# TensorE turns the identity onto itself in three places of an attention opening

## The chip, the core and the metric

The kernel runs on one core of one Trainium2 chip. The metric is the device time of the program in microseconds (us), lower is better: 1204.24 us, the median of 3 runs between 1203.88 and 1205.72. The core has five engines that run their own instruction lists and meet by semaphores: TensorE (PE in the profile; its weight loads are PEld), VectorE (DVE), ScalarE (ACT), GpSimd (POOL) and SyncE (SP), which issues transfers.

## The reference

Two layers, each with its residual and its layer norm, on x of 2 sequences x 1024 rows x 256:

```python
# attention: 16 query heads, 4 key/value heads, 128 wide, causal, rotary positions
q, k, v = x @ Wq, x @ Wk, x @ Wv             # split into heads
q, k = apply_rotary(q), apply_rotary(k)      # t * cos + rotate_half(t) * sin
attn = softmax(where(causal, q @ k.T / sqrt(128), min))
out = ((attn @ v) * head_scale) @ Wo
x = layernorm(x + out)
# soft mixture of 16 experts with 128 slots each
dispatch, combine = softmax over rows and over slots of (x_n @ mu_n)
out = combine @ (gelu(slot_in @ W1 + b1) @ W2 + b2)
x = layernorm(x + out)
```

## The kernel before, in words

The whole program is one launch: attention for both sequences (to some 820 us), then the experts. Products are taken in fp32r, with each operand split into a rounded part and a remainder, and three products of parts (`PARTS`) for one product of the reference. The rounding is ScalarE's, the remainder is a subtraction on VectorE or GpSimd.

The order of the work is written out by `plan_attention` (line 23) as one list of items. Each engine walks the same list and issues its own kinds of items in that order, so an item that waits holds back all later items of its engine. `done[kind]` is a semaphore that counts the finished items of a kind.

The opening, in the order of the plan:

- SyncE loads the identity (`ident`), x (1 MB), the weights of the first key and query, the rotary tables, the weights of v and of the second query (lines 389 to 409).
- `turn_x` (line 479): TensorE waits for x and transposes its 16 tiles of 128 x 128 in two halves with the identity (line 485). ScalarE rounds each half (`xT_hi`, line 655), VectorE makes the remainder (`xT_lo`, line 811).
- GpSimd scales the key's weights and splits all weights (lines 906, 931, 934).
- `first` (line 487, products in line 496): the first key and query projection, each in two halves of 512 columns, six products each; `project` of v (twelve, line 510) stands between the two halves.
- The rotations of the first key and query on VectorE: `near`, `far`, `join` (lines 820 to 832), then `part_hi` on ScalarE (line 679) and `part_lo` on VectorE (line 836).
- `scores` (line 536), `max` (line 845), `exp` (line 701) of the first two row tiles of head 0. Between them and the turn of v come the rotations of the second halves.
- `turn_v` (line 514, transposes in line 520): v is transposed in eight tiles. It waits for `take` of v (line 669) and, by `free_ring`, for the `far` of the query's second half, whose bank it writes.
- ScalarE copies it (`v_copy`, line 673) and rounds it (`v_hi`, line 683), GpSimd makes the remainder (`v_lo`, line 959). GpSimd then does weights and the rotation of the second head's query (`times_cos` 973, `times_sin` 976, `rope_add` 980); ScalarE rounds its result (`rope_hi`, line 690), which stands in ScalarE's list ahead of a later `exp` of head 0.
- `project` of the second query (line 510) follows `turn_v` on TensorE, then the other scores of head 0.

PSUM holds a ring of four banks for projections, scores and outputs; two banks for transposed exponentials (`turned`); and two for the weighed values (`mix`), which are written for the first time by the first `weigh` item of head 0 (line 572), with `start=True`.

Of the kernel before, what the change touches and what calls it, by code (L numbers as in the profile page):

```python
# [14 lines left out]
P = 128  # L15
# [201 lines left out]
def attend(shared, w1_d, gamma_d, beta_d, row_scale_d, nc, y_sb, slot_vectors, mu_loaded, mu_d, x_d, wq_d, wk_d, wv_d, wo_d, head_scale_d, cos_d, sin_d, ident_d, hidden_d):  # L217
# [19 lines left out]
    def count(kind, *which):  # L237

        return at[(kind, *which)] + 1
# [5 lines left out]
    def banks_of(item):  # L245

        return (2 if item[2] >= 4 else 1) if item[0] == "scores" else BANKS[item[0]]

    ring_at, ring_before, held, place = {}, {}, {}, 0
    for item in plan:  # L250
        if item[0] == "scores" or item[0] in BANKS:
            n = banks_of(item)
# [16 lines left out]
    with ExitStack() as ctx:  # L269
# [3 lines left out]
        def psum(name, shape, dt=F32):  # L273
            return ctx.enter_context(nc.psum_tensor(name, shape, dt))

        def sem(name):
# [4 lines left out]
        rows, units, ident, gamma, beta = (  # L281
            shared[name] for name in ("rows", "units", "ident", "gamma", "beta"))
# [38 lines left out]
        mix = psum("mix", [P, 2, BANK])  # L321
# [13 lines left out]
        def ring_cols(item, start, width):  # L335

            lo = ring_at[item] * BANK + start
            return ring[:, lo:lo + width]
# [5 lines left out]
        def weights_at(who, n):  # L344

            if (who, n) in (("q", 1), ("v", 0)):
                return wo_sb[:, "qv".index(who), :, :].rearrange("p a (c d) -> p a c d", c=KT)
            return wq_sb if who == "q" else wkv_sb
# [87 lines left out]
        def _(pe):  # L436
            pe.wait_ge(ident_loaded, 16)

            def free_ring(item):

                for kind, *which in ring_before[item]:
                    if kind == "turn_x":
                        pe.wait_ge(done["xT_lo"], count("xT_lo", *which))
                    if kind == "first":
                        pe.wait_ge(done["far"], count("far", *which))
                    if kind == "project":
                        pe.wait_ge(done["take"], count("take", *which))
                    if kind == "turn_v":
                        pe.wait_ge(done["v_copy"], count("v_copy", *which))
                    if kind == "scores":  # L450
                        pe.wait_ge(done["exp"], count("exp", *which))
                    if kind == "output":
                        pe.wait_ge(done["add_output"], count("add_output", *which))
                    if kind == "mu_sums":
                        pe.wait_ge(done["mu_taken"], count("mu_taken", *which))
                    if kind == "turn_unit":
                        pe.wait_ge(done["unit_lo"], count("unit_lo", *which))

            for item in plan:
                kind, *which = item  # L460
                if kind == "mu_sums":

                    (i,) = which
                    pe.wait_ge(done["mu_fold"], i + 1)
                    pe.wait_ge(unit_ready, 2)
                    free_ring(item)
                    for k in range(2):
                        last = nc.tensor.matmul(ring_cols(item, k, 1), units[:, 0, k * S:(k + 1) * S], unit[:, 0:1], start=True, stop=True)
                    last.then_inc(done[kind], 1)
                if kind == "turn_unit":  # L470

                    (j,) = which
                    pe.wait_ge(done["row_unit"], j + 1)
                    free_ring(item)
                    for t in range(2):
                        for c in range(KT):
                            last = nc.tensor.transpose(ring_cols(item, (2 * c + t) * P, P), units[:, t, c * P:(c + 1) * P], ident[:, :])
                    last.then_inc(done[kind], 1)
                if kind == "turn_x":

                    b, c = which
                    pe.wait_ge(x_loaded[b], 16)
                    free_ring(item)
                    for t in range(TILES):
                        last = nc.tensor.transpose(ring_cols(item, t * P, P), y_sb[:, b * TILES + t, c * P:(c + 1) * P], ident[:, :])
                    last.then_inc(done[kind], 1)
                if kind == "first":

                    who, half = which
                    w = weights_at(who, 0)  # L490
                    pe.wait_ge(done["weights_lo"], count("weights_lo", who, 0))
                    pe.wait_ge(done["xT_lo"], count("xT_lo", 0, KT - 1))
                    free_ring(item)
                    passes = [(c, a, m) for c in range(KT) for a, m in PARTS]
                    for k, (c, a, m) in enumerate(passes):
                        last = nc.tensor.matmul(ring_cols(item, 0, BANK), w[:, a, c, :], xT[0][:, m, c, half * BANK:(half + 1) * BANK],
                                                start=k == 0, stop=k == len(passes) - 1)
                    last.then_inc(done[kind], 1)
                if kind == "project":

                    who, n = which
# [12 lines left out]
                if kind == "turn_v":  # L514

                    (G,) = which
                    pe.wait_ge(done["take"], count("take", "v", G))
                    free_ring(item)
                    for t in range(TILES):
                        last = nc.tensor.transpose(ring_cols(item, t * P, P), v_sb[:, G % 2, t * P:(t + 1) * P], ident[:, :])  # L520
                    last.then_inc(done[kind], 1)
                if kind == "scores":
                    H, i = which
                    G = H // SHARE
# [14 lines left out]
                if kind == "turn_exps":  # L539

                    H, w, p = which
                    n = flow_at[tuple(which)]
# [10 lines left out]
                if kind == "weigh":  # L553

                    H, w, p = which
                    n, G, window = flow_at[tuple(which)], H // SHARE, window_at[H, w]
# [1501 lines left out]
```

## Time and profile before

| | us |
|---|---|
| median of 3 runs | 1204.24 (1203.88 to 1205.72) |
| profiled execution | 1204.42 |
| its span, first to last instruction | 1202.6 |
| TensorE busy in the span | 1139.5 |
| VectorE, ScalarE, GpSimd busy | 804.0, 791.9, 712.2 |

The span is one profiled execution; 1.8 us of its time lie around it. A start in a timeline counts from the first instruction. A line of a timeline merges like instructions that follow each other: start, time from the first start to the last end, engine, line, operation, output and inputs, count. In square brackets stands how long the engine had been idle before, and which engine or transfer ended that. The granted clock of TensorE is 1.00 at 2.4 GHz and 0.50 at 1.2 GHz; its mean over this span is 0.986. A transpose is a matmul with the identity, and shows as MATMUL with a LDWEIGHTS of its own.

### The profile page before, as it was taken

The page shows a single profiled execution, that of the slowest core. Times are in us where ns is not written, and L with a number is a line of the kernel's source. Part 1 is how long each engine was busy: PE and PEld are TensorE (multiplying, and loading weights), DVE is VectorE, ACT ScalarE, POOL GpSimd, SP SyncE. Part 2 cuts the span into 40 slices and gives each one's busy share as a digit, 9 for nine tenths or more (in the row PEclk, how much of TensorE's full clock was granted, in tenths as well). Part 3 has the DMA queues.
Part 4 walks back from the last instruction along what each step waited for, and adds up shares of the span by engine and source line. Part 5 has one row for each costly group of instructions (what it writes and reads, how often), then busy time and mean ns, then how long its engine had stood idle before and what let it go on. Part 6 is the DMA issues. An engine that isn't in the chain of part 4 may idle for free. (4 is left out here: it accounts for less than half of the span.)

```text
span 1202.6 us, 23558 instructions
## 1 busy us (share of the span) xinstructions
PE 1139.5 (95%) x8096; PEld 1048.5 (87%) x8096; DVE 804.0 (67%) x1899; ACT 791.9 (66%) x1654; POOL 712.2 (59%) x485
## 2 busy tenths in 40 slices
PE   5899999999999999999999999999999999999977
PEld 4799999999998998899999999998778888898866
DVE  4575676666677568667676766776676575777767
ACT  2566766666675666678776766664477795567654
POOL 2677667667774765678676675530276654565521
PEclk9899999999999999999999999999999999999989
DMA  3231121111211112111111111200101101010011
GB/s 101 71 123 45 36 53 45 32 28 50 58 28 32 45 32 58 39 37 28 49 37 48 32 45 36 49 7 19 36 23 27 28 18 32 19 28 19 10 44 36
DMA packets 48789, 47.57 MB, mean 40 GB/s; under 512 B 13080, under 2 KB 43288, under 8 KB 48416
## 3 DMA queue, kind: packets, MB, share of 16 engines
q1 hardware_dynamic: 48384, 45.99, 14.8%
q8 instruction: 67, 1.10, 0.4%
q14 instruction: 50, 0.41, 0.1%
q10 hardware_dynamic: 288, 0.07, 0.0%
HBM read 24.03 MB, written 2.10 MB: 22 GB/s over the span
## 5 line engine op out<-in xcount | busy, mean ns | idle before, releaser
L536 PE MATMUL ring<-kT,qT 128*128 128x384 f32 (+5 forms) x1152 | 244.2, 347 | 3.1 <-ACT exps L701 2.6
L701 ACT ACTIVATE exps<-ring,neg_max 128x128 f32<-128x128 f32 (+7 forms) x256 | 189.3, 742 | 55.9 <-DVE neg_max L845 55.0
L845 DVE CUSTOM_DVE_ANT_0 ring<-ring,hidden 128x128 f32<-128x128 f32 (+7 forms) x256 | 191.6, 769 | 22.0 <-PE ring L536 21.1
L718 ACT ACTIVATE exp_parts<-turned 128x512 fp32r<-128x512 f32 x192 | 114.6, 597 | 133.9 <-PE turned L551 113.6
L536 PEld LDWEIGHTS ring<-kT,qT 128*128 128x128 f32 x1152 | 186.0, 189 | 14.3 <-issue 3.7
L572 PE MATMUL mix<-exp_parts,v_parts 128*128 128x256 f32 x1152 | 184.5, 296 | 0.4 <-DVE exp_parts L863 0.4
L551 PE MATMUL turned<-ident,exps 128*128 128x128 f32 x1152 | 178.5, 273 | 4.5 <-DVE exp_parts L863 3.8
L551 PEld LDWEIGHTS turned<-ident,exps 128*128 128x128 f32 x1152 | 141.3, 141 | 22.8 <-issue 3.6
L863 DVE TENSOR_TENSOR exp_parts<-turned,exp_parts 128x512 fp32r<-128x512 f32 x192 | 131.9, 687 | 29.3 <-ACT exp_parts L718 29.1
L572 PEld LDWEIGHTS mix<-exp_parts,v_parts 128*128 128x128 f32 x1152 | 149.4, 190 | 0.6 <-DVE exp_parts L863 0.6
L973 POOL TENSOR_TENSOR cos_part<-taken,cos_sb 128x1024 f32<-128x1024 f32 x38 | 91.3, 2402 | 94.7 <-ACT taken L669 94.7
L857 DVE TENSOR_TENSOR diag_parts<-turned,diag_parts 128x256 fp32r<-128x256 f32 x128 | 54.0, 422 | 123.4 <-ACT diag_parts L711 123.4
L510 PE MATMUL ring<-xT,parts 128*128 128x512 f32 x528 | 132.8, 401 | 2.2 <-ACT exps L701 2.2
L976 POOL TENSOR_TENSOR rotated<-rotated,sin_sb 128x1024 f32<-128x1024 f32 x38 | 91.1, 2398 | 71.1 <-DMA rotated<-taken 71.1
L510 PEld LDWEIGHTS ring<-xT,parts 128*128 128x128 f32 x528 | 97.1, 190 | 21.7 <-issue 2.6
L584 PE MATMUL ring<-wo_sb,mixed 128*128 128x256 f32 x768 | 105.9, 287 | 1.2 <-DVE mixed L851 1.2
L878 DVE SCALAR_TENSOR_TENSOR y_sb<-ring,inv_sum,y_sb 128x256 f32<-128x256 f32 x256 | 105.7, 476 | 0.4 <-PE ring L584 0.3
L584 PEld LDWEIGHTS ring<-wo_sb,mixed 128*128 128x128 f32 x768 | 96.3, 191 | 1.9 <-DVE mixed L851 1.8
L980 POOL TENSOR_TENSOR cos_part<-cos_part,rotated 128x1024 f32<-128x1024 f32 x38 | 91.2, 2401 | 5.4
L851 DVE TENSOR_TENSOR mixed<-mix,mixed 128x256 fp32r<-128x256 f32 x128 | 53.6, 419 | 60.3 <-ACT mixed L725 57.7
L1577 PE MATMUL ffn_spread<-ffn_slots,ffn_weights 128*128 128x258 f32 x672 | 87.3, 288 | 5.0 <-DVE ffn_weights L1895 4.8
L1577 PEld LDWEIGHTS ffn_spread<-ffn_slots,ffn_weights 128*128 128x128 f32 x672 | 84.9, 193 | 7.2 <-DVE ffn_weights L1895 5.9
(225 smaller groups left out, 2185.1 us busy)
## 6 DMA issues: line engine op xcount, KB each, us to landing
rotated<-taken SPq DMA_DIRECT2D x76, 256.0 KB, 3.7
raw_q<-in_L_attn_Wq_dram SPq DMA_DIRECT2D x32, 128.0 KB, 3.6
raw_o<-in_L_attn_Wo_dram SPq DMA_DIRECT2D x32, 128.0 KB, 3.3
ffn_mu_next<-in_L_ffn_mu_dram SPq DMA_DIRECT2D x28, 128.0 KB, 2.4
y_sb<-in_L_attn_x_dram SPq DMA_DIRECT2D x2, 1024.0 KB, 7.4
exps_and_mu<-in_L_ffn_mu_dram SPq DMA_DIRECT2D x1, 2048.0 KB, 9.6
ffn_w_sb<-in_L_ffn_W_dram SPq DMA_DIRECT2D x8, 256.0 KB
ffn_w_sb<-in_L_ffn_W_dram SPq DMA_DIRECT2D x14, 128.0 KB, 2.6
```

The lines of the kernel that those rows point to most:

```text
L510: last = nc.tensor.matmul(ring_cols(item, half * BANK, BANK), w[:, a, c, :], xT[b][:, m, c, half * BANK:(half + 1) * BANK], start=k == 0, ...
L536: last = nc.tensor.matmul(ring_cols(item, half * BANK, piece), qT[:, H % QUERIES, a, i * P:(i + 1) * P], kT[:, G % 2, m, half * piece:(hal ...
L551: last = nc.tensor.transpose(bank[:, k * P:(k + 1) * P], exp_row(w, i)[:, j * P:(j + 1) * P], ident[:, :])
L572: last = nc.tensor.matmul(mix[:, window % 2, 0:PAIR], v_parts[:, G % 2, a, j * P:(j + 1) * P], parts[:, m, half * PAIR:(half + 1) * PAIR], ...
L584: last = nc.tensor.matmul(ring_cols(item, t * D, D), mixed[:, window % 2, a, t * P:(t + 1) * P], wo_sb[:, H % 2, m, :], start=k == 0, stop ...
L701: nc.scalar.activation(dst, tile, ACT.Exp, bias=neg_max[:, H % 2, i:i + 1], scale=-1.0, accum_out=row_sum[:, H % 2, i:i + 1]).then_inc(don ...
L718: nc.scalar.activation(exp_parts[:, slot % HELD, 0, :], turned[:, n % 2, :], ACT.Copy).then_inc(done[kind], 1)
L845: nc.vector.tensor_tensor_reduce(tile, tile, later, -1.0, 3.0e38, ALU.add, ALU.min, neg_max[:, H % 2, i:i + 1]).then_inc(done[kind], 1)
L863: nc.vector.tensor_tensor(exp_parts[:, slot % HELD, 1, :], turned[:, n % 2, :], exp_parts[:, slot % HELD, 0, :].bitcast(F32), ALU.subtract ...
L878: last = nc.vector.scalar_tensor_tensor(y_row, ring_cols(("output", H, w), t * D, D), inv_sum[:, H % 2, i:i + 1], y_row, ALU.mult, ALU.add)
L973: nc.gpsimd.tensor_tensor(part, taken[:, :], cos_sb[:, :], ALU.mult).then_inc(done[kind], 1)
L1577: last = nc.tensor.matmul(spread_ps[:, t % 2, 0:WIDE], weights[:, a, k, t * P:(t + 1) * P], slots[:, m, k, :], start=k == 0 and n == 0, st ...
```

## The change

A function `idle_products(n)` issues n transposes of the identity, with the identity as the other operand, into the first 128 columns of the second bank of `mix`. It is called in three places of TensorE's list: 26 right after the identity has landed, before the first `turn_x`; 16 before the first `first` item, ahead of its waits; 45 before the first `turn_v`, ahead of its waits. Nothing waits for them and they signal nothing. All other engines' lists stay as they are.

```diff
--- before.py
+++ after.py
@@ -436,6 +436,13 @@
         def _(pe):
             pe.wait_ge(ident_loaded, 16)
 
+            def idle_products(n):
+
+                for _ in range(n):
+                    nc.tensor.transpose(mix[:, 1, 0:P], ident[:, :], ident[:, :])
+
+            idle_products(26)
+
             def free_ring(item):
 
                 for kind, *which in ring_before[item]:
@@ -487,6 +494,8 @@
                 if kind == "first":
 
                     who, half = which
+                    if item == ("first", "k", 0):
+                        idle_products(16)
                     w = weights_at(who, 0)
                     pe.wait_ge(done["weights_lo"], count("weights_lo", who, 0))
                     pe.wait_ge(done["xT_lo"], count("xT_lo", 0, KT - 1))
@@ -514,6 +523,8 @@
                 if kind == "turn_v":
 
                     (G,) = which
+                    if G == 0:
+                        idle_products(45)
                     pe.wait_ge(done["take"], count("take", "v", G))
                     free_ring(item)
                     for t in range(TILES):
```

## Rows read from the trace of the kernel before

**Rows 1.** Page, busy us (share of the span) and instructions of each engine

```profile
PE 1139.5 (95%) x8096; PEld 1048.5 (87%) x8096; DVE 804.0 (67%) x1899; ACT 791.9 (66%) x1654; POOL 712.2 (59%) x485
```

**Rows 2.** Timeline of TensorE, opening: start us, us, engine, line, what [idle before <-releaser]

```profile
9.18 3.65 PE L485 MATMUL ring<-ident,y_sb 128*128 128x128 f32 x16 [9.18 <-DMA y_sb<-in_L_attn_x_dram]
15.25 5.46 PE L496 MATMUL ring<-xT,parts 128*128 128x512 f32 x12 [2.42 <-DVE xT L811]
...
23.61 2.88 PE L496 MATMUL ring<-xT,parts 128*128 128x512 f32 x12
26.33 0.85 PE L536 MATMUL ring<-kT,qT 128*128 128x128 f32 x6
32.64 1.94 PE L520 MATMUL ring<-ident,v_sb 128*128 128x128 f32 x8 [5.46 <-DVE rotated L827]
34.23 4.89 PE L510 MATMUL ring<-xT,wo_sb 128*128 128x512 f32 x12
```

**Rows 3.** Instructions of lines 496 and 520, ns min/median/max, first and last start

```profile
L496 PE MATMUL ring<-xT,parts x24: 389/510/767, 15.2 to 26.1; 128*128 128x512 f32 x24
...
L520 PE MATMUL ring<-ident,v_sb x64: 270/272/449, 32.6 to 744.4; 128*128 128x128 f32 x64
```

**Rows 4.** Stretches: us, busy of each engine, then granted clock, DMA share, GB/s

```profile
31.44:38.27 6.83, 5.63 (x18) 4.80 (x19) 3.02 (x5) 2.71 (x3) 1.46 (x1) 0.50 0.00 0
36.81:49.88 13.07, 12.17 (x63) 10.05 (x63) 5.33 (x12) 5.29 (x12) 12.69 (x9) 0.94 0.17 42
50.67:52.10 1.43, 0.00 (x0) 0.03 (x1) 0.00 (x0) 1.43 (x4) 1.05 (x1) 1.00 0.00 0
365.95:369.36 3.41, 3.41 (x18) 3.41 (x18) 1.26 (x4) 2.62 (x6) 0.00 (x0) 0.50 0.02 5
1157.84:1164.66 6.82, 4.56 (x21) 4.56 (x22) 3.89 (x6) 4.11 (x6) 0.00 (x0) 0.50 0.23 77
```

**Rows 5.** Timeline of TensorE, the first head

```profile
44.79 0.60 PE L551 MATMUL turned<-ident,exps 128*128 128x128 f32 x4
...
52.10 1.63 PE L536 MATMUL ring<-kT,qT 128*128 128x512 f32 x6 [1.44 <-ACT exps L701]
```

**Rows 6.** Timeline of ScalarE and VectorE, opening

```profile
11.16 1.03 ACT L655 ACTIVATE xT<-ring 128x1024 fp32r<-128x1024 f32 x1 [8.22 <-PE ring L485]
...
13.92 1.22 DVE L811 TENSOR_TENSOR xT<-ring,xT 128x1024 fp32r<-128x1024 f32 x1 [0.41 <-ACT xT L655]
...
18.19 0.69 DVE L820 TENSOR_TENSOR cos_part<-ring,cos_sb 128x512 f32<-128x512 f32 x1 [3.04 <-PE ring L496]
...
24.48 1.01 ACT L669 ACTIVATE v_sb<-ring 128x1024 f32<-128x1024 f32 x1
...
26.81 0.30 DVE L845 CUSTOM_DVE_ANT_0 ring<-ring,hidden 128x128 f32<-128x128 f32 x1 [1.51 <-PE ring L536]
...
33.32 0.63 ACT L679 ACTIVATE qT<-cos_part 128x512 fp32r<-128x512 f32 x1 [2.19 <-DVE cos_part L832]
...
34.62 1.02 ACT L673 ACTIVATE v_sb<-ring 128x1024 f32<-128x1024 f32 x1 [0.67 <-PE ring L520]
```

**Rows 7.** Timeline of GpSimd and ScalarE, after v is split

```profile
36.81 2.38 POOL L959 TENSOR_TENSOR v_parts<-v_sb,v_parts 128x1024 fp32r<-128x1024 f32 x1 [19.93 <-ACT v_parts L683]
...
49.91 1.06 ACT L690 ACTIVATE qT<-cos_part 128x1024 fp32r<-128x1024 f32 x1 [3.50 <-POOL cos_part L980]
```

**Rows 8.** Timeline of SyncE's queue, the identity's issue

```profile
0.74 0.39 SPq L389 DMA_DIRECT2D ident<-const_ident_dram  x1
```

**Rows 9.** DMA issues of the opening: what, KB each, median us to landing

```profile
ident<-const_ident_dram SPq DMA_DIRECT2D x1, 64.0 KB, 2.1
```

**Rows 10.** Timeline of TensorE, a run of turns at half clock

```profile
365.81 1.81 PE L485 MATMUL ring<-ident,y_sb 128*128 128x128 f32 x8 [0.87 <-ACT exps L701]
367.41 0.85 PE L551 MATMUL turned<-ident,exps 128*128 128x128 f32 x3
```

**Rows 11.** Timeline of TensorE, a long wait in the second half

```profile
1160.10 6.13 PE L1577 MATMUL ffn_spread<-ffn_slots,ffn_weights 128*128 128x258 f32 x32 [4.38 <-DVE ffn_weights L1895]
```

## The prediction

> **What bounds the kernel now.** I read the share of busy time first: TensorE is busy in 95% of the span [rows 1], so past the opening each microsecond lost or won on TensorE is lost or won at the end. The timeline of TensorE [rows 2] then shows the places where it is not the bound: nothing before 9.18 us (x is awaited), nothing between the last turn of x (9.18 + 3.65 = 12.83) and 15.25, nothing between the first scores (26.33 + 0.85 = 27.18) and 32.64. These are the three places where the new products go.
>
> The same rows show its speed. The twelve products at 15.25 take 5.46 us, the same twelve forms at 23.61 take 2.88. The shortest one lasts 0.389 us [rows 3], so the later ones step by (2.88 - 0.39)/11 = 0.226 us; the earlier ones, by 5.46/12 = 0.455 with their ends, at about half that rate. The two levels of the clock are 1.2 and 2.4 GHz. The page prints a granted clock of 1.00 over this stretch, but the steps say 1.2 GHz, as at 34.23 (4.89 for twelve), where 0.50 is printed from 31.44 to 38.27 us [rows 4]. The turns of x step by some 0.215 us ((3.65 - 0.42)/15, with 0.42 for the last), so they are at the low level too; at the high one four turns take 0.60 us and one 0.27 [rows 3, 5], a step of (0.60 - 0.27)/3 = 0.11.
>
> The chain of the opening, from the other engines [rows 6]: x is turned (8 tiles), ScalarE rounds that half (1.03 us), VectorE takes the rest (1.22 us), twice over; the first projection; then an almost unbroken row of VectorE from 18.19 until ScalarE can round the last rotation at 33.32. It has one long break: VectorE waits 1.51 us before 26.81 for the first scores. ScalarE then copies the turned v (34.62) and splits it, and GpSimd subtracts at 36.81 [rows 7]. From there GpSimd is busy 12.69 of 13.07 us [rows 4], until its sum for the second head's query ends at 49.88. ScalarE stands 3.50 us for that sum [rows 7], with the next exponentials queued behind the wait; TensorE waits for those from 50.67 to 52.10 [rows 4, 5]. So at 52.10 us the start of v's subtraction on GpSimd decides, not TensorE.
>
> **The change part by part.** It adds 26, 16 and 45 turns, removes nothing, moves nothing and adds no wait. They write a PSUM area that nobody reads before the first weighing overwrites it.
>
> *The 26.* The identity lands 2.1 us after its issue at 0.74, so at 2.84; x is turned from 9.18 [rows 2, 8, 9]. At the low level they take 26 x 0.215 = 5.6 us and end at 8.4, before x. They cost nothing themselves, at either level: the wait for x covers them, with 0.7 us to spare. What they can do is raise the clock. The best row for that: from 365.95 to 369.36 the granted clock was 0.50, with TensorE busy all of the 3.41 us; it opened on eight turns and three more [rows 4, 10], some 2.0 us of turns, and then the clock was back. I take it that turns count as work and that the clock is up when x lands.
>
> The Trainium skill ("TensorE: Matmul & The Clock Gate", Part 4: PE-mode transpose) says the opposite: full rate does not engage for transposes, as they do not count as busy in the same way. By it the sum would be that of the second rival below. The stretch just quoted speaks against it, but was mixed.
>
> *Turning and splitting x at the high level.* The eighth turn ends near 9.18 + 7 x 0.11 + 0.27 + 0.02 (a longer first step) = 10.24, not 11.12, so ScalarE starts at 10.28 (0.88 earlier). Now ScalarE and VectorE set the pace: 10.28 + 1.03 + 0.1 = 11.41, and VectorE's two subtractions follow each other, 11.41 + 2 x 1.22 + 0.02 = 13.87, against 13.92 + 1.22 = 15.14. The first projection starts at 13.98 instead of 15.25: 1.27 us.
>
> *The 16.* From 10.95 they take 16 x 0.11 = 1.75 us, end at 12.7 and lie inside the wait. (At the low level they take 16 x 0.215 = 3.4 us in a wait of 2.42: 0.8 us late, counting the last turn's tail.)
>
> *The first projections.* Six products end 0.3 + 4 x 0.226 + 0.39 = 1.6 us after their start, instead of 2.9: VectorE starts at 15.62, not 18.19, 2.57 us earlier. Its row to 26.81 - 1.51 = 25.30 now ends at 22.73. The scores also need the copy of v, 24.48 + 1.01 = 25.49, now 22.92. TensorE's 36 products have been done since 22.4. Scores at 23.0, VectorE's maximum at 26.81 - 3.33 = 23.48: of its 1.51 us wait, half goes.
>
> *The 45.* Until the last rotation frees the bank TensorE would idle 5.4 us, from 23.9 to 32.64 - 3.33 = 29.3. The products take 45 x 0.11 = 4.95 us: inside, by 0.45. The turns of v then run at the high level and end at 30.36, but ScalarE first has to round the last rotation (33.32 + 0.63 - 3.33 = 30.62), so the copy of v starts at 30.66 instead of 34.62. The gain of the chain is 3.96 us, and GpSimd keeps it: subtraction at 32.85, sum ready at 45.92, TensorE's wait ends at 48.14 instead of 52.10.
>
> *What is late next.* TensorE itself is further ahead: turns of v from 29.3, then twelve products at 0.226 until 33.19, against 34.23 + 4.89 = 39.12, so 5.93 us. Its work is up to 5.93 earlier, GpSimd's only 3.96: the wait grows from 1.43 to 1.43 + 1.97 = 3.4 us. After 1.43 us the clock stayed up [rows 4]. After a wait of 4.38 us at 1160.10 it did not: half clock from 1157.84 to 1164.66, of which 2.26 us lay in the wait [rows 4, 11]; after the 5.46 us before 32.64 it was down from 31.44 to 38.27, with 1.20 in the wait [rows 2, 4]. So I expect a fall. Its price is half of the time at the low level behind the wait: at least none (no fall), at most (6.83 - 1.20)/2 = 2.8; the stretch at 365.95 would be 3.41/2 = 1.7. The wait of 3.4 lies nearest to that of 4.38, (6.83 - 2.26)/2 = 2.3, but by its length between the cases. I take 1.8, the middle of 1.4 (some of the stretch falls on TensorE's own short waits) and 2.3.
>
> *Sum.* -3.96 + 1.8 = -2.2 us. After 52.10 TensorE is the bound, nothing gives it back or adds to it. The profiled execution took 1204.42 us (span 1202.6 and 1.8 around it), 0.18 above the median of 1204.24. 1204.42 - 2.2 = 1202.2; I predict **1202.1 us**, a difference that hardly leaves the 0.2% (2.4 us) that a measurement of this kernel tells from no change. The forecast's own range is 1201.4 to 1203.2.
>
> **The rivals.** *The clock outlives the longer wait*, or the fall lies mostly inside it. For it: the clock stayed up after 1.43 us, and there is slack in TensorE's first products behind the wait. Against: both waits over 4 us in the rows brought it down. Time: 1204.4 - 4.0 = 1200.4.
>
> *Turns alone do not raise the clock.* For it: the eleven turns at 365.95 shared their stretch with matmuls, and no stretch of turns alone is long enough here; the sixteen turns of x left it low. Then the 16 products delay the first projection by 0.8 us, and the whole VectorE row with it. The 45 start at 28.0 at the high level. In the profile the clock fell 4.26 us after the last product (27.18 to 31.44); were turns worth nothing, it would fall about as early here, at 31.5: by then 32 of them are done, the other 13 take 0.215 each and end at 34.3, 0.9 after the bank is free at 33.4. Time: 1204.4 + 0.8 + 0.9 = 1206.1, slower than before; without the second part 1205.2. It decides from the point where the 16 no longer fit into 2.42 us, that is from 0.151 us each.
>
> By the page named above this is the case to expect; the row at 365.95 is why I give it less.
>
> *The clock rises but falls again before it is of use*: if it is up after the first sixteen, at 2.84 + 16 x 0.215 = 6.3, the other ten end at 7.4, with 1.8 us and no work before x. The turns of x would be partly slow again, and half of the 2.57 us goes: 1203.4.
>
> **How the numbers follow.** Forecast 0.57, clock outlives the wait 0.18, turns do not count 0.18, rise and fall 0.07. Faster by over 0.2% means below 1201.83: all of the 0.18, about 0.43 of the forecast's 0.57 (0.25): 0.43. Slower by over 0.2% means above 1206.65: a third of the second rival, 0.06, and 0.02 for a second fall later: 0.08. The rest, 0.49, is within 0.2%. The range reaches down to the clock that stays up, 1200.0, and up into the second rival, 1205.7, which leaves about 0.17 out.
>
> **What would show it.** Right: turns of x that step by 0.11 us, the first projection near 14.0, VectorE's first rotation near 15.6, the copy of v near 30.7, GpSimd's subtraction near 32.9, the wait for the exponentials ending near 48.1 after some 3.4 us, and half clock behind it. Wrong: first-projection steps of 0.43 (turns do not count), a first projection later than 15.25, a turn of v that waits for the 45 products instead of a bank, or a granted clock of 1.00 through 48 to 56 us (then 1200.4).

## The result, and the profile after

The changed kernel takes 1200.24 us (median of 8 runs, 1196.95 to 1200.92), the kernel before in the same sessions 1203.63 (8 runs, 1202.42 to 1205.82): ratio 0.9964, 95% interval 0.9952 to 0.9976, so 0.36% faster, 3.4 us by the medians. The forecast was 1202.1 us, with 0.49 for a time within 0.2% of before and 0.43 for a faster one.

The profiled execution took 1200.38 us (span 1198.6). Its TensorE, first the opening [rows 2], then the wait for the exponentials [rows 5] and what follows:

```profile
3.03 4.95 PE L442 MATMUL mix<-ident 128*128 128x128 f32 x26 [3.03 <-DMA ident<-const_ident_dram]
8.43 1.97 PE L492 MATMUL ring<-ident,y_sb 128*128 128x128 f32 x16 [0.45 <-DMA y_sb<-in_L_attn_x_dram]
10.23 1.91 PE L442 MATMUL mix<-ident 128*128 128x128 f32 x16
13.15 3.00 PE L505 MATMUL ring<-xT,parts 128*128 128x512 f32 x12 [1.01 <-DVE xT L822]
...
23.02 5.08 PE L442 MATMUL mix<-ident 128*128 128x128 f32 x45
28.64 1.06 PE L531 MATMUL ring<-ident,v_sb 128*128 128x128 f32 x8 [0.55 <-DVE rotated L838]
29.46 3.00 PE L519 MATMUL ring<-xT,wo_sb 128*128 128x512 f32 x12
...
47.34 2.40 PE L547 MATMUL ring<-kT,qT 128*128 128x512 f32 x6 [3.32 <-ACT exps L712]
```

The 26, 16 and 45 products stand at 3.03, 10.23 and 23.02. The 16 turns of x take 1.97 us, not 3.65; twelve products take 3.00 at 13.15 and at 29.46, not 5.46 and 4.89. The wait before 47.34 is 3.32 us, not 1.44. Of the same profile, busy times by stretch, with the granted clock as the third number from the end [rows 4]:

```profile
3.03:7.11 4.08, 4.08 (x20) 4.08 (x21) 0.81 (x1) 0.00 (x0) 0.00 (x0) 1.00 0.77 236
...
43.90:47.33 3.43, 0.12 (x2) 0.02 (x1) 0.00 (x0) 2.18 (x4) 2.26 (x2) 1.00 0.00 0
47.91:51.32 3.41, 3.41 (x15) 2.90 (x13) 2.71 (x7) 2.05 (x7) 3.08 (x2) 0.50 0.62 143
```

The clock's record begins at 6.95, with 1.00. What is printed ahead of that is no record: up to 6.93 the turns step by 0.213 us, the low level, and behind it by 0.11. TensorE had done nothing but turns until then (the 26 take 4.95 us in all, 5.6 at the low level). The clock is half from 47.91 to 51.32, and so from 0.57 us behind the end of the wait. The timeline of the other engines in the opening [rows 6, 7], VectorE, ScalarE and GpSimd:

```profile
14.81 0.69 DVE L831 TENSOR_TENSOR cos_part<-ring,cos_sb 128x512 f32<-128x512 f32 x1 [1.76 <-PE ring L505]
...
22.82 0.30 DVE L856 CUSTOM_DVE_ANT_0 ring<-ring,hidden 128x128 f32<-128x128 f32 x1 [0.89 <-PE ring L547]
...
29.33 0.63 ACT L690 ACTIVATE qT<-cos_part 128x512 fp32r<-128x512 f32 x1 [2.19 <-DVE cos_part L843]
...
29.86 1.01 ACT L684 ACTIVATE v_sb<-ring 128x1024 f32<-128x1024 f32 x1
...
32.05 2.40 POOL L970 TENSOR_TENSOR v_parts<-v_sb,v_parts 128x1024 fp32r<-128x1024 f32 x1 [15.77 <-ACT v_parts L694]
```

and of ScalarE at the end of the wait:

```profile
45.15 1.06 ACT L701 ACTIVATE qT<-cos_part 128x1024 fp32r<-128x1024 f32 x1 [5.41 <-POOL cos_part L991]
```

ScalarE now stands 5.41 us for GpSimd's sum [rows 7: 3.50]. x itself landed earlier in this execution: TensorE turns it from 8.43, before from 9.18 [rows 2]. Times below are therefore counted from the first turn of x, and compared for the same matmul of TensorE, idle products left out. In us against the profile of the kernel before; one profiled execution each:

| kernel (products) | x turned at | first projection | behind the turn of v | head 0, outputs | twelfth head | 300 matmuls later | end | ratio of times (95%) |
|---|---|---|---|---|---|---|---|---|
| before, at | 9.18 | 15.2 | 34.2 | 61.2 | 357.6 | 405.0 | 1194.1 | |
| changed (87) | 8.43 | -1.35 | -4.02 | -3.22 | -3.21 | -3.26 | -3.29 | 0.9964 (0.9952 to 0.9976) |
| changed, again | 8.39 | -1.34 | -4.01 | -3.41 | -3.45 | -3.75 | -4.29 | 0.9965 (0.9952 to 0.9978) |
| no products (0) | 8.72 | 0.00 | -1.90 | -1.10 | -0.75 | -0.81 | -1.00 | 1.0001 (0.9992 to 1.0010) |
| 26 alone | 8.83 | -1.34 | -1.33 | -1.33 | -0.85 | -1.00 | -1.19 | 0.9981 (0.9972 to 0.9990) |
| 26 and 16 (42) | 8.83 | -1.34 | -3.23 | -2.45 | -2.52 | -4.25 | -5.62 | 0.9975 (0.9965 to 0.9985) |
| 45 alone | 9.35 | 0.00 | -0.73 | +0.07 | +0.30 | +0.22 | -3.40 | 0.9991 (0.9982 to 0.9999) |
| 16 alone | 9.16 | 0.00 | -1.91 | -1.10 | -1.24 | -4.93 | -4.55 | 0.9972 (0.9961 to 0.9982) |
| clock held (115) | 9.15 | -1.34 | -4.01 | -3.98 | -4.07 | -7.98 | -11.02 | 0.9930 (0.9915 to 0.9944) |
| clock held, again | 8.75 | -1.35 | -4.02 | -4.02 | -4.10 | -7.41 | -9.87 | 0.9929 (0.9916 to 0.9942) |
| rounding later (87) | 9.22 | -1.34 | -4.01 | -4.04 | -2.65 | -4.28 | -4.41 | 0.9971 (0.9958 to 0.9984) |
| mu later (87) | 9.01 | -1.35 | -4.02 | -3.20 | -3.27 | -7.85 | -9.93 | 0.9931 (0.9919 to 0.9943) |
| before, mu later (0) | 9.12 | 0.00 | +0.07 | +0.06 | -0.08 | -4.67 | -6.83 | 0.9956 (0.9943 to 0.9969) |
| held, mu later (115) | 9.17 | -1.34 | -4.00 | -4.04 | -4.13 | -8.72 | -12.40 | 0.9931 (0.9916 to 0.9946) |
| 115, none in the wait | 9.69 | -1.34 | -4.01 | -2.10 | -2.18 | -6.15 | -8.30 | 0.9932 (0.9919 to 0.9945) |
| clock held, 103 | 8.53 | -1.34 | -4.01 | -4.02 | -4.11 | -4.20 | -4.44 | 0.9955 (0.9941 to 0.9969) |

### The profile page after: what moved, and what is told of

Same layout as the page of the kernel before. It is cut to its first block and busy times, and to the rows that moved or that the text cites. A ratio compares the mean times of both kernels' runs of the same rounds, so it can differ in the third digit from the quotient of the medians.

```text
span 1198.6 us, 23731 instructions
## 1 busy us (share of the span) xinstructions
PE 1145.1 (96%) x8183; PEld 1055.2 (88%) x8183; DVE 804.2 (67%) x1899; ACT 791.9 (66%) x1654; POOL 712.1 (59%) x485
```

## The experiments

**The parts alone.** The calls of the change with other counts:

```diff
-            idle_products(26)   # and 16, 45
+            idle_products(0)    # c0: 0, 0, 0; then 26, 0, 0; 26, 16, 0; 0, 0, 45; 0, 16, 0
```

No products:

> All three calls issue no product: the kernel before. First theory (the chain gains 4.0 us counted from x, the fall of the clock behind the longer wait takes 0.8 back, and x came 0.75 us earlier in the one execution by chance): ratio 1.000, and x is turned somewhere between 8.4 and 9.3 us. Rival (x lands earlier because of the products): ratio 1.000 and x turned near 9.2 us here, near 8.4 in every kernel with the 26.

Ratio 1.0001. x was turned from 8.72, and over the sixteen profiles from 8.39 to 9.69 with the 26 or more and from 8.72 to 9.35 without: the earlier x is scatter of the execution as far as these show. Its timeline of TensorE held a surprise:

```profile
8.72 3.65 PE L492 MATMUL ring<-ident,y_sb 128*128 128x128 f32 x16 [8.72 <-DMA y_sb<-in_L_attn_x_dram]
14.79 3.00 PE L505 MATMUL ring<-xT,parts 128*128 128x512 f32 x12 [2.42 <-DVE xT L822]
...
31.87 3.70 PE L519 MATMUL ring<-xT,wo_sb 128*128 128x512 f32 x12
...
49.73 2.28 PE L547 MATMUL ring<-kT,qT 128*128 128x512 f32 x6 [2.61 <-ACT exps L712]
```

Twelve products at 14.79 take 3.00 us: in this execution the clock's record begins at 12.91 with 1.00, raised by the sixteen turns of x alone. In the profile of before it came at 21.2, between products. The same kernel starts at either level by the execution, and this one was 1.1 us shorter at head 0. The forecast had taken the slow start of its one profile for fixed.

> The 26 products alone. First theory: x's turns at 0.11 us each, first projection 1.3 us earlier counted from x; then 3.0 us without work, so the clock may fall there again; VectorE's first rotation 1.3 to 2.6 us earlier; the turn of v at half clock as before, TensorE's wait for the exponentials about 1.4 us as before. In all -1.3 to -2.6 us, ratio 0.998 to 0.999. Rival (all of the gain is the clock's first rise): -4 us, ratio 0.9965.

As expected: -1.34 at the first projection, then the clock fell in the wait that the 16 had covered (half from 12.81 to 19.64) and the twelve products took 5.46 us again:

```profile
8.83 1.97 PE L492 MATMUL ring<-ident,y_sb 128*128 128x128 f32 x16 [1.40 <-DMA y_sb<-in_L_attn_x_dram]
13.55 5.46 PE L505 MATMUL ring<-xT,parts 128*128 128x512 f32 x12 [2.75 <-DVE xT L822]
```

> The 26 and the 16, without the 45. First theory: VectorE's first rotation 2.6 us and the first scores 3.3 us earlier, counted from x; the clock falls in the 5.4 us before the turn of v, whose copy is then 3.3 us earlier (not 4.0); TensorE is no further ahead than GpSimd, the wait for the exponentials stays near 1.4 us and the clock up behind it. In all -3.3 us, as much as with the 45: ratio 0.997. Rival (the 45 carry their 0.6 to 1.4 us to the end): -2.0 to -2.7 us, ratio 0.998.

-3.23 behind the turn of v, as expected, but the wait for the exponentials was 2.48 us and not 1.4, because the half clock (25.58 to 32.40) ended earlier than in the profile of before, and the clock fell behind it. So the theory missed the wait: at the twelfth head this profile is at -2.52, as the rival had it, and the changed kernel at -3.21 and -3.45. There the 45 carry 0.7 to 0.9 us on, by these profiles; the ratio, 0.9975, can't tell the two apart.

> The 45 alone. First theory: everything to the first scores as before; the turn of v at full clock, its copy 0.6 us earlier (ScalarE rounds the last rotation first); TensorE 2.6 us earlier at the next scores, so the wait for the exponentials grows by 2.0 to some 3.4 us, the clock falls behind it and takes 0.8 back. In all 0 to +0.2 us, ratio 1.000. Rival (the 45 carry their gain to the end): -0.6 to -1.4 us, ratio 0.999.

TensorE's timeline with the 45 alone, up to the wait:

```profile
27.22 5.08 PE L442 MATMUL mix<-ident 128*128 128x128 f32 x45
32.84 1.07 PE L531 MATMUL ring<-ident,v_sb 128*128 128x128 f32 x8 [0.55 <-DVE rotated L838]
...
51.52 2.35 PE L547 MATMUL ring<-kT,qT 128*128 128x512 f32 x6 [3.29 <-ACT exps L712]
```

-0.73 behind the turn of v, +0.07 at head 0: the wait grew to 3.29 us, the fall took 0.8 back, and the 45 alone bring nothing. The ratio of 0.9991 is under what this gives; the profiled execution gained its 3.4 us after 405, where falls of the clock were missing.

> The 16 alone, without the 26 and the 45. By the forecast's slower rival they overrun the 2.4 us wait by 0.8 us where the clock is low: +0.8 us, ratio 1.0007. Theory (turns count as work): the sixteen turns of x and the 16 raise the clock between them, so the first projections run at 0.23 us a step even where they start 0.8 us late: VectorE starts 0.5 us or more earlier; the turn of v as before. -0.5 to -1.5 us, ratio 0.999.

The rival is wrong: the 16 took 2.28 us, as the clock rose among them at 13.34, and the first projection came where it had been. The ratio of 0.9972 is more than expected; of the profile's -4.55 us, 3.7 fall at the twelfth head (below). At head 0 it is at -1.10, as the kernel without products was in its profile: that the 16 alone bring anything in the opening is not shown.

**The price of the fall.** TensorE is kept at work through the wait:

```diff
+                    if (H, i) == (0, 7):
+                        for _ in range(14):
+                            nc.tensor.matmul(mix[:, 1, PAIR:PAIR + P], ident[:, :], ident[:, :], start=False, stop=False)
                     if H == 0:
                         pe.wait_ge(done["part_lo"], ...
```

> The changed kernel once more, beside the next three. Theory (price 0.8: the chain gains 4.0 us counted from x, the clock's fall behind the longer wait costs 0.8 and not 1.8, because TensorE's first steps there wait for VectorE and ScalarE anyway): ratio 0.997; counted from x's first turn, the wait for the exponentials ends at 38.9 us, as in the first profile. Rival (x lands earlier with the 26): x's first turn at 8.4 us again; by the theory anywhere from 8.4 to 9.4.

Ratio 0.9965, x at 8.39 again, wait ended 38.87 us after x's first turn (first profile 47.34 - 8.43 = 38.91; before 52.10 - 9.18 = 42.92).

> The changed kernel with 14 plain fp32 products of the identity (some 0.22 us each) ahead of the scores that wait for the exponentials, so that TensorE works through that wait. Both theories: clock 1.00 behind the wait, which ends where it did. Theory (price 0.8): head 0's first outputs start 7.2 us after the end of the wait, not 8.15, and the time is 0.8 us under the changed kernel's, ratio 0.996 to before. Rival (price 1.8, as forecast): 1.8 us under it, ratio 0.995.

TensorE's timeline of this kernel at the wait, where the 28 are the 14 calls:

```profile
44.56 3.29 PE L538 MATMUL mix<-ident 128*128 128x128 f32 x28
48.08 1.61 PE L550 MATMUL ring<-kT,qT 128*128 128x512 f32 x6 [0.23 <-ACT exps L715]
```

and its stretch behind the wait, as long as the half clock of the changed kernel, with the clock third from the end:

```profile
48.08:51.49 3.41, 3.21 (x19) 2.64 (x20) 2.17 (x5) 2.57 (x6) 3.41 (x2) 1.00 0.45 91
```

The clock stays at 1.00 and the wait ends where it did (48.08 - 9.15 = 38.93). At head 0's outputs this kernel is at -3.98, the changed one at -3.22 and -3.41: the fall costs 0.6 to 0.8 us, and so to the twelfth head (-4.07). But the time was 5.3 us under the changed kernel's, which neither theory had. The rest comes later:

> The kernel that holds the clock through the wait, once more. In its first profile it led the changed kernel by 0.8 us from head 0 to 357 us, and by another 7 us only later, where a VectorE instruction of 16 columns at the twelfth head took 0.62 us and not 2.31 (GpSimd happened to run 0.9 us later) and four later falls of the clock were missing. Theory (price 0.8, the rest by chance): lead of 0.8 us to 357 us again, the 2.31 us and the later falls back, ratio 0.995 to 0.997. Rival (holding the clock removes the later losses too): ratio 0.993 again, VectorE's instruction 0.6 us again.

The rival's 0.993 came out again. The place is the twelfth head. The timeline of VectorE there, in the changed kernel:

```profile
356.64 2.31 DVE L774 TENSOR_SCALAR inv_mu<-inv_mu,scale 128x16 f32<-128x16 f32 x1
358.87 0.68 DVE L874 TENSOR_TENSOR exp_parts<-turned,exp_parts 128x512 fp32r<-128x512 f32 x1
```

and of GpSimd, in the same kernel:

```profile
348.18 2.41 POOL L987 TENSOR_TENSOR rotated<-rotated,sin_sb 128x1024 f32<-128x1024 f32 x1 [2.00 <-DMA rotated<-taken]
...
356.55 2.37 POOL L995 TENSOR_TENSOR qT<-cos_part,qT 128x1024 fp32r<-128x1024 f32 x1
```

The same of VectorE in the kernel that holds the clock:

```profile
355.97 0.62 DVE L777 TENSOR_SCALAR inv_mu<-inv_mu,scale 128x16 f32<-128x16 f32 x1
```

and of GpSimd in that kernel:

```profile
348.97 2.39 POOL L990 TENSOR_TENSOR rotated<-rotated,sin_sb 128x1024 f32<-128x1024 f32 x1 [2.89 <-DMA rotated<-taken]
...
355.94 0.61 POOL L964 TENSOR_TENSOR wo_sb<-raw_o,unit 128x256 fp32r<-128x256 f32 x1
...
357.33 2.40 POOL L998 TENSOR_TENSOR qT<-cos_part,qT 128x1024 fp32r<-128x1024 f32 x1
```

VectorE's instruction of 16 columns takes 2.31 us where it starts just behind GpSimd's of 2.37 (356.64 and 356.55), and 0.62 where GpSimd is later and it starts just behind a GpSimd instruction of 0.61 (355.97 and 355.94). GpSimd is later because its transfer landed later (it waited 2.89 us and not 2.00). The 2.31 us make TensorE wait 1.66 and 0.88 us, and the clock fell behind that (half from 361.93 to 365.35). In the kernel before it is the same; its VectorE, where GpSimd had started 2.38 us of work at 360.55:

```profile
360.64 2.32 DVE L763 TENSOR_SCALAR inv_mu<-inv_mu,scale 128x16 f32<-128x16 f32 x1
```

The half clock from 365.95 [rows 4, 10] is the end of this loss.

**The loss at the twelfth head.** The item is moved two steps on, where GpSimd idles:

```diff
-        if H == 12 and n == 6:
+        if H == 12 and n == 8:
             plan.append(("mu_inv",))
```

> The changed kernel with the item of that VectorE instruction (the inverse norms of mu, twelfth head) two steps later in the plan, where GpSimd idles. Theory (where VectorE's 2.31 us beside GpSimd's 2.37 occurs, it costs 1.7 us and the fall behind it up to 2.1 more, whatever the products do): the instruction takes 0.6 us or less, no wait of 1.66 us at 358 us, 3 to 4 us under the changed kernel: ratio 0.993 to 0.994. Rival: it costs no more than 1 us: ratio 0.996.

The same instruction of VectorE in this kernel:

```profile
360.46 0.23 DVE L774 TENSOR_SCALAR inv_mu<-inv_mu,scale 128x16 f32<-128x16 f32 x1
```

It takes 0.23 us; -3.27 before, -7.85 behind: the loss is 4.6 us where it occurs, more than expected.

> The kernel before, with only that item moved. Theory: 3 to 4 us under before, ratio 0.997: the loss at the twelfth head stands in the kernel before too and is no part of the change. Rival: ratio 1.000.

-0.08 before, -4.67 behind; 5.3 us by the medians. The loss stands in the kernel before too. Of the 4.6 us of its profile 3.0 are there when the half clock of before begins, and 1.6 are lost in its 3.41 us. The profiles of 26 and 16 and of the later rounding (below) have the 2.31 us but no half clock behind them, and gain 1.6 to 1.7 us there in the table.

> Both: the clock held through the wait, and the item moved. Theory: 0.8 us under mu_later, ratio 0.9925 to 0.993, the best so far. Rival (holding the clock removes the later losses by itself): as hold_again.

No better than either alone by time (1194.95 us; mu_later 1194.72): the two remove the same loss, and the 0.8 that is left between them at head 0 does not show in so few runs.

**Why holding the clock removed it.** Two kernels separate the number of products from the hold: 40, 26 and 49 in the three places of the change (115), and the hold with 8 plain products, each two matmuls (87 + 16 = 103).

> 40, 26 and 49 products in the three places of the change: 115 in all, as many as in the kernel that holds the clock, but none in the wait for the exponentials. Theory (the number of products decides where TensorE's fetches of instructions fall; with 115, as with 16 alone, one falls 9.1 us before the marker at the twelfth head and delays the rotation's transfer and with it GpSimd, so that VectorE's instruction escapes it): fetch at -9.1 us, VectorE's instruction 0.6 to 0.8 us and not 2.31, clock falling behind the wait, up to 0.3 us lost before x; 3 to 4 us under the changed kernel, ratio 0.993 to 0.994. Rival (holding the clock is what removes the loss): 2.31 us, ratio 0.9965.

> The kernel that holds the clock, with 8 plain products in the wait and not 14: 103 in all, so the fetches fall elsewhere. Both: clock 1.00 behind the wait, 0.8 us under the changed kernel up to 357 us. Theory: if no fetch falls between 9.2 and 5.5 us before the marker, VectorE's instruction takes 2.31 us again and the ratio is 0.9955 to 0.996; if one does, 0.993. Rival (holding the clock decides): 0.6 us and 0.993 whatever the fetches.

Both as the theory said. The view of the transfers, in four us that begin 10.1 us before a marker (TensorE's 2301st matmul, at 357.60 in the profile of before); by queue the packets, MB and share, and for a transfer the count, size and us to its landing. First 115 without the hold:

```profile
q1 hardware_dynamic: 315, 0.60, 60.3%
q8 instruction: 1, 0.02, 2.0%
...
rotated<-taken SPq DMA_DIRECT2D x2, 256.0 KB, 4.4
```

and the hold with 103:

```profile
q1 hardware_dynamic: 328, 0.61, 65.7%
...
rotated<-taken SPq DMA_DIRECT2D x2, 256.0 KB, 3.6
```

With 115 products a fetch of instructions (q8) stands in it and the rotation's transfers take 4.4 us; with 103, as with 87, there is none and they take 3.6. The changed kernel's fetches fall 17.0 and 16.4 us before the marker and 0.1 and 0.2 behind; those of the kernels with 115, held or not, at -9.1 to -9.2, soon after the two transfers are issued (-9.9 and -9.4); with 16 at -9.1 as well; with 103 at -5.5, when the transfers land. In all sixteen profiles the two go together: the second transfer takes 4.2 to 4.8 us in the five with a fetch there, 3.9 in the other eleven. That the fetch itself holds the transfers up is read from this; no run moved a fetch alone. GpSimd follows, in the kernel with 115 without the hold:

```profile
351.39 2.38 POOL L987 TENSOR_TENSOR rotated<-rotated,sin_sb 128x1024 f32<-128x1024 f32 x1 [2.91 <-DMA rotated<-taken]
```

and VectorE in it:

```profile
358.41 0.60 DVE L774 TENSOR_SCALAR inv_mu<-inv_mu,scale 128x16 f32<-128x16 f32 x1
```

GpSimd in the hold with 103:

```profile
347.38 2.41 POOL L990 TENSOR_TENSOR rotated<-rotated,sin_sb 128x1024 f32<-128x1024 f32 x1 [2.00 <-DMA rotated<-taken]
```

and VectorE in it:

```profile
355.86 2.30 DVE L777 TENSOR_SCALAR inv_mu<-inv_mu,scale 128x16 f32<-128x16 f32 x1
```

So the 5 us that the hold seemed to bring are 0.8 for the clock and the rest for where 28 more matmuls put a fetch. What the table shows beyond 405 us (up to 4 us more) are falls of the clock that occur in some executions and not in others; the runs here don't say by what.

**Another order.** The rounding that held up ScalarE is moved behind the exponentials:

```diff
             if H == 0:
-                split_rope("q", 1)
+                plan.append(("project", "q", 2)); deferred.append(("take", "q", 2))
...
             top(H, 7)
+            if H == 0:
+                split_rope("q", 1)
+                deferred.extend([(kind, "q", 2) for kind in ("swap", "times_cos", "times_sin", "rope_add")])
```

> The changed kernel with the rounding of the second head's rotated query moved behind the exponentials that stood in its queue (and the transfers and products of the third query's rotation moved behind it). Theory: no wait of 3.3 us; TensorE goes on 3.4 us earlier and next waits some 2 us for GpSimd's remainder, before the scores of the second head; these start 2.6 us earlier than in the changed kernel; ratio 0.994 to 0.995. Rival (GpSimd's chain is the bound whatever stands behind it): the same time as the changed kernel, ratio 0.997.

TensorE's timeline behind the first scores:

```profile
44.65 1.56 PE L551 MATMUL ring<-kT,qT 128*128 128x512 f32 x6
...
49.69 1.48 PE L551 MATMUL ring<-kT,qT 128*128 128x384 f32 x6 [2.46 <-POOL qT L999]
...
63.50 1.06 PE L496 MATMUL ring<-ident,y_sb 128*128 128x128 f32 x8 [1.29 <-ACT exps L716]
```

The 3.32 us are gone, and 2.46 stand before the scores of the second head, as expected. But the clock fell there as well (half from 51.09 to 54.51), which leaves -4.04 at head 0, and the third query's rotation now comes behind GpSimd's weights, and TensorE waits 1.29 us at 63.50: -4.04 becomes -2.65. The time is the changed kernel's, as the rival had it. No kernel here is clearly better than moving the item of the twelfth head on top of the change.

## Why the prediction was wrong

Right were the steps of the opening. Counted from x's first turn, before against after: VectorE's first rotation 9.01 and 6.38 us, so 2.63 earlier (forecast 2.57); copy of v 25.44 and 21.43, 4.01 earlier (3.96); GpSimd's subtraction 27.63 and 23.62, 4.01; end of the wait 42.92 and 38.91, 4.01 (3.96). The 16 ended 1.01 us and the 45 0.55 us before their covers did. The wait grew to 3.32 us (3.4), and the clock fell behind it, as forecast. Nothing gave the gain back: -3.22 at head 0, -3.29 at the end.

Turns alone raised the clock, so the rival that they don't is wrong, and so is, for these kernels, the Trainium skill's remark on transposes ("TensorE: Matmul & The Clock Gate", Part 4: PE-mode transpose): the record begins at 1.00 at 6.95 with nothing but turns before it, and so at 12.91 in the kernel without products.

Wrong was the size of one term, **the price of the clock's fall: 1.8 us forecast, 0.6 to 0.8 measured** in the changed kernel, by holding the clock. With 0.8 the sum is -3.96 + 0.8 = -3.2 us, which is the 3.2 to 3.4 of the profiles at the twelfth head. The 3.4 of the medians is near it too, but that is no second proof: executions of before can start at the high level, and falls beyond 405 us come and go. The profiles of the parts with one half clock of 3.41 us behind this wait lost the same there, 0.8 us each (no products, 26 and 16, 45 alone, 16 alone). I had taken half of the stretch at the low level and set only a little off for TensorE's own waits. Half of 3.41 is 1.7, but behind the wait TensorE stood in a chain with VectorE and ScalarE: the six scores at 47.34 took 0.77 us more (2.40 against 1.63), the turns behind them came only 0.37 later (2.19 against 1.82 after the scores' start), because before the change they waited for VectorE. The lag rose to 1.19 at the end of the half clock and went down to 0.78 by the last turns of the head, where TensorE had waited for the others before. At the twelfth head, in steps where TensorE at the high level waits for nobody, the same 3.41 us cost 1.6, nearly half. Where the half clock lasted 6.82 us, 5.85 of them behind the wait, in the kernel with 115 and no hold (47.63 to 54.45), the price was 4.01 - 2.10 = 1.9: the forecast's value is that of the long fall. Its row among the stretches, with the clock third from the end:

```profile
47.63:54.45 6.82, 5.85 (x19) 5.19 (x20) 3.57 (x9) 4.91 (x11) 5.23 (x3) 0.50 0.52 122
```

The rival "the clock outlives the longer wait" had nearly the measured time (1200.4) by luck: its reason, a clock that stays up, did not occur. The profiled pair differs by more, 1204.42 - 1200.38 = 4.04 us: 3.29 of the change and 0.75 of an x that came earlier.

## What to carry to other kernels

Idle work on TensorE pays where a chain of dependences runs through it at the low clock, and its gain is read from that chain: here turning x, the first projection and the turn of v, while the twelve products behind them only lengthened a later wait. A fall of the clock cost near half its length only where TensorE alone was the bound (1.6 of 3.41 us, against 0.8 behind the wait); subtract what the other engines hold it up there anyway. Instructions that are added far ahead can move a fetch into a transfer, and with the later transfer two instructions out of a collision 300 us on: before a gain is put down to an edit, compare the same instruction through the whole trace, and build the same number of instructions without the edit.

## What the hardware showed

- A VectorE instruction on 128 x 16 elements took 2.31 us behind a GpSimd instruction of 2.37 that had started 0.09 us before it, 0.62 behind one of 0.61 that had started 0.03 before, and 0.23 with GpSimd idle. The Trainium skill ("SBUF — State Buffer", Who interferes with whom) has VectorE's two-port modes and GpSimd share a port pair, where the first to start blocks the other for its whole instruction; these rows agree in the times, but no row shows the mode.
- With the number of TensorE's instructions the places of its instruction fetches move; one fetch of 0.02 MB during two transfers of 256 KB went with landings after 4.4 us instead of 3.6.
- The same kernel's opening ran at either clock by the execution (the record begins at 12.91 or at 21.2, no products in both).
